# State-space stage: product and scan in halves of 512 columns, ordered by semaphores of VectorE instead of drains

### What is the reference?

```python
delta = softplus(d_raw @ dt_proj_w + dt_proj_b)
dA  = exp(delta[..., None] * A)                      # decay of each state
dBx = (delta * xc)[..., None] * Bm[:, :, None, :]    # what each token adds
def step(h, inp):
    dA_t, dBx_t, c_t = inp
    h = dA_t * h + dBx_t
    return h, einsum('bdn,bn->bd', h, c_t)
_, ys = scan(step, h0, (dA, dBx, Cm))                # along the 64 tokens of a sequence
y = ys + xc * D_skip
out = (y * silu(res)) @ out_proj_w + out_proj_b
```

### Which lines change?

Product and scan are issued for each half of the channels by itself. Instructions of VectorE that read what an earlier one wrote wait for a semaphore that the earlier one raises, where there was a drain of the engine. The counts that other engines wait for are doubled. The same is done for the excess, the deltas and the statistics; one drain is left at the end of the stage.

```diff
 # chunk of VectorE
-                        bx = PS[:, B_X:B_X + HALVES, :]
-                        nc.vector.tensor_tensor(bx, u[:, q, :, :], PS[:, B_B, :].unsqueeze(1).to_broadcast(
-                            [P, HALVES, CHUNK]), ALU.mult).then_inc(Z["bx_ready"], 1)
-                        dve.drain()
+                        for m in range(HALVES):
+                            if n >= 1 or not is_first(c):
+                                dve.wait_ge(Z["h_ready"], HALVES * DSTATE * c + HALVES * (n - 1) + m + 1)
+                            nc.vector.tensor_tensor(PS[:, B_X + m, :], u[:, q, m, :], PS[:, B_B, :], ALU.mult
+                                                    ).then_inc(Z["bx_ready"], 1)
                         dve.wait_ge(Z["dA_ready"], DSTATE * c + n + 1)
                         if n >= NH or not is_first(c):
                             dve.wait_ge(Z["hC_ready"], DSTATE * c + n - NH + 1)
-                        nc.vector.tensor_tensor_scan(hs[:, n % NH, :, :].rearrange("p m n -> p (m n)"),
-                                                     dA[:, n % NA, :, :, :].rearrange("p m b q -> p (m b q)"),
-                                                     bx.rearrange("p m n -> p (m n)"),
-                                                     0.0, ALU.mult, ALU.add).then_inc(Z["h_ready"], 1)
-                        dve.drain()
+                        for m in range(HALVES):
+                            dve.wait_ge(Z["bx_ready"], HALVES * DSTATE * c + HALVES * n + m + 1)
+                            nc.vector.tensor_tensor_scan(hs[:, n % NH, m, :],
+                                                         dA[:, n % NA, m, :, :].rearrange("p b q -> p (b q)"),
+                                                         PS[:, B_X + m, :], 0.0, ALU.mult, ALU.add
+                                                         ).then_inc(Z["h_ready"], 1)
                         run_slots(table, n, c, q)
 # excess, deltas
-                    nc.vector.scalar_tensor_tensor(o, w, -1.0, e, ALU.add, ALU.subtract)
-                    dve.drain()
+                    nc.vector.scalar_tensor_tensor(o, w, -1.0, e, ALU.add, ALU.subtract).then_inc(Z["excess_ready"], 1)
...
-                    nc.vector.tensor_tensor(w, z, o, ALU.subtract)
-                    dve.drain()
+                    dve.wait_ge(Z["excess_ready"], c + 1)
                     for m in range(HALVES):
+                        nc.vector.tensor_tensor(sp_w[:, m, :], zc[:, m, :], sp_c[:, m, :], ALU.subtract
+                                                ).then_inc(Z["less_ready"], 1)
+                    for m in range(HALVES):
+                        dve.wait_ge(Z["less_ready"], HALVES * c + m + 1)
 # finish
-                    dve.drain()
+                    dve.wait_ge(done, c + 1)
                     for k in range(TPC):
                         take_stats(X, TPC * c + k)
-                    dve.drain()
 # TensorE, ScalarE and GpSimd wait for doubled counts, for instance
-                            pe.wait_ge(Z["bx_ready"], DSTATE * c + n)
+                            pe.wait_ge(Z["bx_ready"], HALVES * DSTATE * c + HALVES * n)
-                        pool.wait_ge(Z["h_ready"], DSTATE * c + n + 1)
+                        pool.wait_ge(Z["h_ready"], HALVES * DSTATE * c + HALVES * (n + 1))
```

More of the change, by code:

```diff
@@ L1045, in mamba @@
                 "bc3_ready", "delta_ready", "u_ready", "bb_done", "cb_done", "cb_ready", "dA_ready", "bx_ready", "h_ready",
-                "hC_ready", "hC_used", "yt_ready", "yg_ready", "op_done", "pads_ready", "sres_ready")}
+                "hC_ready", "hC_used", "excess_ready", "less_ready", "yt_ready", "yg_ready", "op_done", "pads_ready", "sres_ready")}
             done = s("m_done")
@@ L1254, in chunk @@
                             if n + 1 >= NA or not is_first(c):
-                                act.wait_ge(Z["h_ready"], DSTATE * c + n + 2 - NA)
+                                act.wait_ge(Z["h_ready"], HALVES * DSTATE * c + HALVES * (n + 2 - NA))
                             decay(c, n + 1, q, n + 1)
@@ L1291, in excess @@
                     w, e, o = (x[:].rearrange("p m n -> p (m n)") for x in (sp_w, sp_e, sp_c))
-                    nc.vector.scalar_tensor_tensor(o, w, -1.0, e, ALU.add, ALU.subtract)
-                    dve.drain()
+                    nc.vector.scalar_tensor_tensor(o, w, -1.0, e, ALU.add, ALU.subtract).then_inc(Z["excess_ready"], 1)
                 def deltas(c, q):
                     dve.wait_ge(Z["ln_ready"], c + 1)
-                    w, z, o = (x[:].rearrange("p m n -> p (m n)") for x in (sp_w, zc, sp_c))
-                    nc.vector.tensor_tensor(w, z, o, ALU.subtract)
-                    dve.drain()
+                    dve.wait_ge(Z["excess_ready"], c + 1)
                     for m in range(HALVES):
+                        nc.vector.tensor_tensor(sp_w[:, m, :], zc[:, m, :], sp_c[:, m, :], ALU.subtract
+                                                ).then_inc(Z["less_ready"], 1)
+                    for m in range(HALVES):
+                        dve.wait_ge(Z["less_ready"], HALVES * c + m + 1)
                         last = nc.vector.scalar_tensor_tensor(delta[:, q, m, :], PS[:, B_DT[m], :], dtb[:, m:m + 1],
@@ L1352, in vector @@
                 finish(CHUNKS - 1, (CHUNKS - 1) % 2)
+                dve.drain()
             def gpsimd(pool):
```

### What did one profiled run look like?

The page is one execution under the profiler, slowest core; times in us unless marked ns, Lnnn a source line. Parts: engine busy times, 40 slices in busy tenths (PEclk is TensorE's granted clock), DMA queues, the critical chain, the costliest instruction groups (busy, mean ns, idle before and its releaser), DMA issues.

```text
span 2046.9 us, 56316 instructions
## 1 busy us (share of the span) xinstructions
PE 1659.5 (81%) x20475; PEld 1092.8 (53%) x20476; DVE 1329.1 (65%) x2564; ACT 957.1 (47%) x2220; POOL 792.1 (39%) x541
## 2 busy tenths in 40 slices
PE   1999997767788778877763889389999979998585
PEld 1777774433333323332253778366676646666575
DVE  3666665758999999899964434555555556667423
ACT  1555554446666666666422555233343323332343
POOL 0111113435666676676636744211111022222553
PEclk9999998988889888988966989789999979997788
DMA  4000030000000000000002321400000300000223
GB/s 129 18 15 15 15 103 1 0 1 0 1 0 1 0 0 0 0 0 0 0 15 70 77 55 56 109 17 16 13 15 13 99 3 0 0 0 10 71 60 112
DMA packets 88425, 56.81 MB, mean 28 GB/s; under 512 B 15832, under 2 KB 81235, under 8 KB 88336
## 3 DMA queue, kind: packets, MB, share of 16 engines
q1 hardware_dynamic: 80128, 40.87, 7.7%
q0 software_dynamic: 7168, 12.71, 1.9%
q10 hardware_dynamic: 1040, 2.10, 0.4%
HBM read 38.71 MB, written 19.01 MB: 28 GB/s over the span
## 4 chain that ended last, share of the span: by engine, by line
PE 55%; DVE 23%; issue 6%; DVEq 4%; POOL 3%; DMA 3%; ACT 2%; POOLq 2%; SPq 1%; ACTq 0%
DVE hs L1341 11%; PE PS L487 7%; DVE PS L1335 6%; PE PS L1586 5%; PE PS L1575 4%; PE PS L524 4%; PE PS L492 3%; PE PS L531 3%; PE PS L1151 3%; PE PS L514 2%; PE PS L445 2%; PE PS L541 2%; PE PS L388 2%; POOL rows_by_expert L1846 2%; PE PS L465 2%
## 5 line engine op out<-in xcount | busy, mean ns | idle before, releaser
L824 POOL TENSOR_TENSOR qexp<-qT,mask 128x512 f32<-128x512 f32 (+1 forms) x96 | 127.4, 1327 | 734.4 <-DVE qT L629 458.4
L1400 POOL TENSOR_TENSOR hC<-hs,Cb 128x1024 f32<-128x1024 f32 x128 | 313.6, 2450 | 183.5 <-DVE hs L1341 151.7
L1341 DVE TENSOR_TENSOR_SCAN hs<-dA,PS 128x1024 f32<-128x1024 f32 x128 | 292.7, 2287 | 20.4 <-issue 20.1
L1151 PE MATMUL PS<-hC,ident 128*128 128x512 f32 x512 | 276.3, 667 | 13.0 <-POOL hC L1400 9.7
L641 DVE TENSOR_REDUCE negm<-PS 128x8 bf16<-128x1024 f32 (+1 forms) x160 | 195.0, 1219 | 57.9 <-PE PS L445 53.2
L786 ACT ACTIVATE pT<-PS 128x512 f32<-128x512 f32 x192 | 107.4, 595 | 163.6 <-PE PS L492 102.6
L1246 ACT ACTIVATE dA<-delta,Aneg 128x504 f32<-128x504 f32 x256 | 167.9, 705 | 21.7 <-DVE delta L1301 21.3
L1335 DVE TENSOR_TENSOR PS<-u,PS 128x1024 f32<-128x1024 f32 x128 | 157.1, 1228 | 27.5 <-PE PS L1163 11.4
L1151 PEld LDWEIGHTS PS<-hC,ident 128*128 128x128 f32 x512 | 104.8, 211 | 129.3 <-issue 101.2
L1586 PE MATMUL PS<-E_W,hT 128*128 x1024 | 145.1, 286 | 14.0 <-issue 10.9
L487 PE MATMUL PS<-qexp,kT 32*128 32x256 f32 x1024 | 144.9, 400 | 3.9 <-ACT pT L783 1.8
(11 more groups left out here) (284 smaller groups left out, 3327.3 us busy)
## 6 DMA issues: line engine op xcount, KB each, us to landing
xin<-rows_by_expert SPq DMA_DIRECT2D x128, 65.0 KB, 1.8
ctxb<-in_ctx SPq DMA_DIRECT2D x64, 128.0 KB, 2.1
E_W<-in_ffn_W SPq DMA_DIRECT2D x32, 256.0 KB, 5.6
yb<-rows_by_token_U SPq DMA_DIRECT2D x16, 256.0 KB, 4.7
rows_by_expert<-zrows SPq DMA_DIRECT2D x32, 65.0 KB
yb<-rows_by_token_V SPq DMA_DIRECT2D x8, 256.0 KB, 4.0
out<-X SPq DMA_DIRECT2D x8, 256.0 KB, 3.8
rows_by_expert<-XN,idx_g POOLq DMA_INDIRECT x96, 2.4
```

What stands on the lines that cost most here:

```text
L824: nc.gpsimd.tensor_tensor(qexp[:, p, 0:QN].rearrange("p (b h q) -> p b h q", b=BPT, h=HG), qT[:, p, :].rearrange("p (b q) -> p b q", b=BPT ...
L1151: last = nc.tensor.matmul(PS[:, B_Y[m], :], ident[:], hC[:, n % NX, m, :], start=n == 0, stop=n == DSTATE - 1)
L1341: nc.vector.tensor_tensor_scan(hs[:, n % NH, :, :].rearrange("p m n -> p (m n)"), dA[:, n % NA, :, :, :].rearrange("p m b q -> p (m b q)") ...
L1400: nc.gpsimd.tensor_tensor(hC[:, n % NX, :, :], hs[:, n % NH, :, :], Cb[:, n % 2, :].unsqueeze(1).to_broadcast([P, HALVES, CHUNK]), ALU.mul ...
```

### How long did it take before?

| what | value |
|---|---|
| time, median of 3 runs | 2049.23 us (2047.66 to 2054.95) |
| profiled execution, its own time | 2048.73 us |
| its span in the profile | 2046.9 us |
| TensorE matmul busy | 1659.5 us (81%) |
| VectorE busy | 1329.1 us (65%) |
| ScalarE busy | 957.1 us (47%) |
| GpSimd busy | 792.1 us (39%) |
| scan, L1341, 128 instructions | 292.7 us busy, mean 2287 ns |
| product, L1335, 128 instructions | 157.1 us busy, mean 1228 ns |
| chain that ended last, by engine | PE 55%, DVE 23% |
| chain that ended last, by line | scan L1341 11%, product L1335 6% |

### What was predicted before the run?

VectorE was taken to set the pace for most states. 11 x 0.32 = 3.5 us plus some 0.5 per chunk, times 8 chunks, gave 32 us, taken as 29 for possible waits: 2020 us, range 2003 to 2045.

### What happened to the run time?

Change in run time: -0.9%.

The changed kernel takes 2031.37 us (2029.4 to 2034.52, 4 runs) against 2049.05 us of the kernel before: ratio 0.991, 95% interval 0.9885 to 0.9934, 17.7 us less. The profiled execution took 2029.4 us, with a span of 2027.3 us.

A forecast was written before the change was run, and what follows sets the result against it.

The forecast's parts named there:

- The cost of four instructions in place of two: State-space stage on VectorE: half products of 0.69 us and half scans of 1.22, together 3.82 us, nothing won by themselves.
- The gain of a state: State-space stage on VectorE: no drain gaps and four overlaps of 0.075 us, 3.84 to 3.52 us, 0.32 less.
- States 1 to 5 should win nothing: In each chunk the product already waits for TensorE's broadcasts, 3.87 us apart; only the other 11 states gain 0.32 us.
- the forecast gain of 4 us in a chunk: State-space stage, per chunk: 3.5 us from 11 states plus some 0.5 us from other drains; 32 us over 8 chunks.
- the last term of the sum: Drains around the excess, the deltas and the statistics: their removal was to give some 0.5 us per chunk.

### Why was the prediction partly right: the gain in the states came, and more than half of it was lost beside GpSimd?

**The cost of four instructions in place of two** was forecast at 0.69 us for a half product and 1.22 for a half scan. They measured 0.683 and 1.202 us.

**The gain of a state** was forecast as 3.84 to 3.52 us, by taking the gaps away and by an overlap of 0.075 us between neighbours. It measured 3.84 to 3.42: 2 x 0.683 + 2 x 1.202 = 3.77 us, less an overlap of 0.09 at each of four borders. The reason given, that no instruction waits for its direct neighbour any more, was shown by two runs. With whole width and semaphores a state took 3.75 us, with halves and drains 3.95. Neither the drain nor the width alone is what cost; a result needed by the very next instruction is. The Trainium skill, page "VectorE: DVE Perf Modes", section "The DRAIN you can't avoid", says that behind an operation the next does not start until the pipe is empty, but that one that is "not held" starts earlier. The trace shows the second: the halves begin 0.08 us ahead of their neighbour's end.

**"States 1 to 5 should win nothing"** was too strict. States that TensorE sets did stay at 3.9 us, but in four of the 8 chunks only state 5 waited, and in the last none: in all, the waits for the broadcast grew from 11.4 to just 13.4 us. With the larger gain of a state this makes the forecast gain of 4 us in a chunk too small. The last chunk, which has no excess and no subtraction, went from 63.86 to 57.61 us, 6.3 less.

**The step that failed** is the last term of the sum, "some 0.5 us for the drains around the excess, the deltas and the statistics". Instead of giving 4 us in 8 chunks, excess and subtraction (two steps on 1024 columns that prepare the next chunk) took 25.6 us more (10.8 to 21.1 and 8.6 to 23.9 us). The forecast looked at these instructions as VectorE's own and not at what GpSimd does at that moment. Before, all but one of the 14 began just ahead of GpSimd's multiplication by C, seven of them by only 0.03 to 0.04 us, took 1.23 us, and GpSimd paid. The one excess at which GpSimd was 0.01 us ahead took 3.42 us, so the trace of the kernel before had the sign in it. The halves of the scan bring VectorE to the excess 0.49 us ahead of ScalarE, which makes its input; GpSimd begins in that gap, and the excess takes 3.01 us. GpSimd also gets its turn between the halves of the subtraction, and the second half takes 2.83 us. Both operands of all these are in SBUF.

**That 17.7 us came where 29 were forecast is in part luck.** Without the loss the change gave 42 us, 13 more than forecast (the run with GpSimd held back, below); the loss took 25 of them. A gain forecast too small and a loss that the sum did not have made up for each other in part.

**The main cause of the measured outcome** is therefore a gain from unbroken issue of VectorE, cut by what it lost where GpSimd began first. With GpSimd held back until the excess is done, and nothing else changed, the kernel took 2006.4 us instead of 2031.4 (ratio to before 0.9789 against 0.991), with the excess at 1.23 us and the subtraction at 0.68 a half. That is 42 us under the time before where the change itself gave 17.7, and more than the 29 forecast. The stage is 25.2 us shorter in it than in the changed kernel; excess and subtraction took 26.9 us less, and the waits for TensorE's broadcasts 1.9 more.

**Not all of the lost time counts.** With the subtraction alone in one instruction it was 15.5 us shorter in all and the time stayed at 2032.7 us: 6.4 us went to longer waits for TensorE's broadcasts and 6.8 to two stops at the loop's end, whose cause stays open. The waits lie in the first states of a chunk and go with TensorE's granted clock there: 0.76 to 0.87 in each of the last seven chunks, where the changed kernel had 0.97 or more in five of them. With GpSimd held back for the subtraction alone the kernel took 2026.7 us, with the same low clock. The excess, the first of the two, is the one that matters: with it the subtraction became short as well. What sets that clock was not tried.

### What carries over to other kernels?

Where VectorE has a chain of dependent instructions, cut them in halves and interleave so that each needs the result of the last but one. Here the gap behind every instruction went and neighbours overlapped, for the price of one fixed cost per added instruction (0.14 us for a product, 0.12 for a scan). Before making an engine faster or splitting an instruction, look at each of its instructions with two operands in SBUF and ask what GpSimd begins at that moment; an order that a few hundredths of a microsecond decide is luck, and one wait on GpSimd makes it certain. Read a change by idle and busy time of the bounding engine together: a loss in busy time hides behind a gain in idle time.

### What did the runs show of the hardware that was not expected?

- Who begins first beside GpSimd decided over 2 us by 0.02 to 0.03 us: VectorE first by 0.03 gave 1.23 us on VectorE and 3.40 on GpSimd; GpSimd first by 0.02 gave 3.42 and 2.35.
- An instruction of VectorE that waits on a count already reached begins 0.08 us before the end of the one ahead; one that waits for the instruction just ahead begins 0.10 to 0.15 us behind its end, and behind a drain 0.16 (0.09 behind the scans of the first and the last chunk).
- One run stopped VectorE twice, 3.6 and 3.2 us, at the end of the loop's body, with 3 transfers on the instruction queue around each; the changed kernel had neither there.
- In the first states of a chunk VectorE waited 0.00 us for TensorE's broadcasts with TensorE's granted clock at 1.00, and 1.02 us with it at 0.87.
